# Attention start of an eight-layer block: first group's transposes and copies ahead of the DRAM way, bf16 residues subtracted by TensorE in PSUM, new paces

### What is the reference?

```python
x = x + attn_a(_layernorm(x))      # (a) 16 heads of 8, rms norm of q and k, rope on the last 508 tokens
x = x + ternary_ffn(_layernorm(x)) # (f) sign weights, gelu, layer norm
x = x + attn_b(_layernorm(x))      # (b) rms norm of q and k, biases
x = x + ternary_ffn(_layernorm(x)) # (g)
x = x + ssm(_layernorm(x))         # (s) scan over 512 tokens, 16 states
x = x + fp4_ffn(_layernorm(x))     # (q) blockwise FP4 of x and weights, silu
x = x + attn_c(_layernorm(x))      # (c) biases, head mask
x = x + fp4_ffn(_layernorm(x))     # (r)
```

```python
q = rms_norm(q, w); k = rms_norm(k, w)          # not in (c)
scores = einsum("bqhd,bkhd->bhqk", q, k) / sqrt(8)
out = einsum("bhqk,bkhd->bqhd", softmax(scores), v).reshape(b, s, 128) @ wo.T
```

### Which lines change?

- The transposes of both pairs of group 0 come ahead of everything of the DRAM way, into banks 0 and 1. Pair 0 is copied out by ScalarE, pair 1 by VectorE.
- The DRAM way then goes through bank 2, q first, then k: TensorE multiplies with the identity into PSUM, ScalarE copies part 0 out as bf16, TensorE adds minus part 0 (a matmul with minus the identity) in the same bank, ScalarE copies part 1, TensorE adds minus part 1, ScalarE copies part 2. VectorE's subtractions and the tile res are gone. These steps are merged by planned time with the maxima and the exponentials; the writes to DRAM go q's three, then k's three.
- The semaphore qk_ready is replaced by the engine's own step count.
- PACE, SPARE, SKEW and W_GRID have other figures; LATE shifts the first copies and the splits by layer. They set only where instructions stand in the engines' lists.

```diff
-A_PARTS = A_QT + 1.0
+A_FIRST = A_QT + 0.1
+A_FIRST_TURN = (A_QT + 2.6, A_QT + 3.4)
+A_FIRST_OUT = (A_QT + 3.4, A_QT + 4.2)
+A_SPLIT_TURN, A_SPLIT_LEN = A_QT + 4.2, 3.5
+A_PARTS = A_SPLIT_TURN + 0.7
 A_WRITE = A_PARTS + 0.6
-A_READ = A_PARTS + 5.6
-A_FIRST = A_QT + 0.1
-A_FIRST_TURN = (A_QT + 2.6, A_QT + 3.6)
-A_FIRST_OUT = (A_QT + 3.2, A_QT + 5.7)
-A_MAX, A_MAX_STEP = A_QT + 5.1, 0.66
+A_READ = A_QT + 14.0
+A_MAX, A_MAX_STEP = A_QT + 4.9, 0.66
...
-    for s, j in ((0, 0), (1, 0), (0, 1), (0, 2), (1, 1), (1, 2)):
-        yield A_WRITE + 0.8 * s + 1.5 * j
+    for s, j in ((0, 0), (0, 1), (0, 2), (1, 0), (1, 1), (1, 2)):
+        yield A_WRITE + A_SPLIT_LEN * s + 1.05 * j
...
-    for s in range(2):
-        yield (A_QT, A_KT)[s]
-        pe.wait_ge(k.qk_ready[s].sem, k.qk_ready[s].at(l, 1))
-        for t in range(NT):
-            last = pe.transpose(k.bank(1 + s)[:, t * P:(t + 1) * P], k.qkp[:, t, s, :], k.ident[:, :])
-        last.then_inc(k.qkT_full.sem, 1)
     for pair in range(FIRST_PAIRS):
-        yield A_FIRST_TURN[pair]
-        if pair:
-            pe.wait_ge(k.res_ready.sem, k.res_ready.at(l, 2))
+        yield A_FIRST_TURN[pair] + k.late[l]
+        if pair == 0:
+            pe.wait_ge(k.first_split.sem, k.first_split.at(l, 2))
         for s in range(2):
-            if pair == 0 and s == 0:
-                pe.wait_ge(k.first_split.sem, k.first_split.at(l, 2))
             for t in range(NT):
                 last = pe.transpose(first_bank(k, pair, s)[0:PRODUCTS, t * P:(t + 1) * P], k.first[:, s, t, pair, :],
                                     k.identb[:, :])
         last.then_inc(k.qkT_full.sem, 1)
+
+    def splits():
+        ready = (k.part0_ready, k.part1_ready, k.part2_ready)
+        for s in range(2):
+            yield A_SPLIT_TURN + A_SPLIT_LEN * s + k.late[l]
+            if s:
+                pe.wait_ge(k.part2_ready.sem, k.part2_ready.at(l, s))
+            for t in range(NT):
+                last = pe.matmul(k.bank(2)[:, t * P:(t + 1) * P], k.qkp[:, t, s, :], k.ident[:, :], start=(t == 0),
+                                 stop=False, skip_group_check=True)
+            last.then_inc(k.split_full.sem, 1)
+            for j in range(2):
+                yield A_SPLIT_TURN + A_SPLIT_LEN * s + 1.4 + 1.05 * j + k.late[l]
+                pe.wait_ge(ready[j].sem, ready[j].at(l, s + 1))
+                pe.matmul(k.bank(2), k.minusb[:, :], k.parts[:, s, j, :], start=False, stop=(j == 1),
+                          skip_group_check=True).then_inc(k.split_full.sem, 1)
...
-                if n < GROUP_TILES and n % (2 * NT) == 0:
-                    pe.wait_ge(k.first_out.sem, k.first_out.at(l, 3 * (n // (2 * NT) + 1)))
+                if n < FIRST_PAIRS:
+                    pe.wait_ge(k.first_out[n].sem, k.first_out[n].at(l, 3))
...
-    yield from by_time(maxima(), exponentials(), turned_outputs())
+    yield from by_time(splits(), maxima(), exponentials(), turned_outputs())
...
-    for s in range(2):
-        yield A_PARTS + 0.8 * s
-        act.wait_ge(k.qkT_full.sem, k.qkT_full.at(l, s + 1))
-        act.activation(k.parts[:, s, 0, :], k.bank(1 + s), ACT.Copy).then_inc(k.part0_ready.sem, 1)
-
-    def first_out(pair):
-        yield A_FIRST_OUT[pair]
-        if l == 0 and pair == 0:
-            act.wait_ge(k.qk_set.sem, k.qk_set_at)
-        act.wait_ge(k.qkT_full.sem, k.qkT_full.at(l, 2 + pair + 1))
-        for e in range(2):
-            rows = slice(HALF * e, HALF * e + SLOT)
-            act.activation(k.Q[e][rows, pair, :], first_bank(k, pair, 0)[rows, :], ACT.Copy)\
-                .then_inc(k.first_out.sem, 1)
-            yield A_FIRST_OUT[pair] + 0.5 * (e + 1)
-        act.activation(k.K[0:PRODUCTS, pair, :], first_bank(k, pair, 1)[0:PRODUCTS, :], ACT.Copy)\
-            .then_inc(k.first_out.sem, 1)
-
-    for s in range(2):
-        yield A_PARTS + 1.5 + 2.3 * s
-        act.wait_ge(k.res_ready.sem, k.res_ready.at(l, s + 1))
-        act.activation(k.parts[:, s, 1, :], k.res[:, s, :], ACT.Copy).then_inc(k.part1_ready.sem, 1)
-        yield from first_out(s)
+    yield A_FIRST_OUT[0] + k.late[l]
+    act.wait_ge(k.qkT_full.sem, k.qkT_full.at(l, 1))
+    if l == 0:
+        act.wait_ge(k.qk_set.sem, k.qk_set_at)
+    for n, (into, out) in enumerate(first_moves(k, 0)):
+        if n:
+            yield A_FIRST_OUT[0] + 0.5 * n + k.late[l]
+        act.activation(into, out, ACT.Copy).then_inc(k.first_out[0].sem, 1)
+
+    def parts_out():
+        ready = (k.part0_ready, k.part1_ready, k.part2_ready)
+        for s in range(2):
+            for j in range(3):
+                yield A_PARTS + A_SPLIT_LEN * s + 1.05 * j + k.late[l]
+                act.wait_ge(k.split_full.sem, k.split_full.at(l, 3 * s + j + 1))
+                act.activation(k.parts[:, s, j, :], k.bank(2), ACT.Copy).then_inc(ready[j].sem, 1)
...
-    return k.bank(2 * pair).bitcast(BF16)[:, s * S:(s + 1) * S]
+    return k.bank(pair).bitcast(BF16)[:, s * S:(s + 1) * S]
+
+
+def first_moves(k, pair):
+
+    for e in range(2):
+        rows = slice(HALF * e, HALF * e + SLOT)
+        yield k.Q[e][rows, pair, :], first_bank(k, pair, 0)[rows, :]
+    yield k.K[0:PRODUCTS, pair, :], first_bank(k, pair, 1)[0:PRODUCTS, :]
...
-    for s in range(2):
-        yield A_PARTS + 0.7 + 0.8 * s
-        dve.wait_ge(k.part0_ready.sem, k.part0_ready.at(l, s + 1))
-        dve.tensor_tensor(k.res[:, s, :], k.bank(1 + s), k.parts[:, s, 0, :], ALU.subtract)\
-            .then_inc(k.res_ready.sem, 1)
-    for s in range(2):
-        yield A_PARTS + 2.2 + 0.8 * s
-        dve.wait_ge(k.part1_ready.sem, k.part1_ready.at(l, s + 1))
-        dve.tensor_tensor(k.parts[:, s, 2, :], k.res[:, s, :], k.parts[:, s, 1, :], ALU.subtract)\
-            .then_inc(k.part2_ready.sem, 1)
+    yield A_FIRST_OUT[1]
+    dve.wait_ge(k.qkT_full.sem, k.qkT_full.at(l, 2))
+    if l == 0:
+        dve.wait_ge(k.qk_set.sem, k.qk_set_at)
+    for n, (into, out) in enumerate(first_moves(k, 1)):
+        if n:
+            yield A_FIRST_OUT[1] + 0.6 * n
+        dve.tensor_copy(into, out).then_inc(k.first_out[1].sem, 1)
...
-W_GRID, W_STEP = (65.6, 66.2, 115.4), 0.5
+W_GRID, W_STEP = (69.1, 72.8, 94.6), 0.5
...
+    steps.done(pool.tensor_scalar(k.minusb[:, :], k.ident[:, :], -1.0, None, ALU.mult))
...
-PACE_EARLY_0 = (1.000, 0.963, 1.000, 1.008, 1.000, 0.984, 1.135, 1.019)
-PACE_EARLY_1 = (1.000, 0.974, 1.001, 0.919, 1.085, 1.246, 1.003, 0.825)
-PACE_LATE_0 = (1.000, 1.000, 1.000, 1.031, 1.082, 1.041, 1.000, 1.132)
-PACE_LATE_1 = (1.000, 1.065, 1.000, 1.027, 0.982, 1.039, 0.999, 0.847)
-SPARE_0 = (2.9, 3.4, 3.1, 1.9, -0.7, 1.5, 28.6, -0.7)
-SPARE_1 = (-1.5, 6.8, 2.9, 1.3, -2.9, 1.9, -3.2, 21.7)
-SKEW = 50.5
+PACE_EARLY_0 = (1.000, 1.495, 1.066, 1.008, 1.000, 1.216, 1.135, 1.002)
+PACE_EARLY_1 = (1.109, 0.974, 1.001, 1.249, 0.984, 1.258, 1.003, 0.817)
+PACE_LATE_0 = (1.000, 1.000, 1.000, 1.031, 1.086, 1.037, 1.000, 1.129)
+PACE_LATE_1 = (1.000, 1.066, 1.000, 1.028, 1.031, 1.041, 0.995, 0.839)
+SPARE_0 = (2.0, 0.9, 2.3, 1.8, -1.1, -0.4, 29.0, 4.3)
+SPARE_1 = (-2.3, 7.6, 2.9, 0.1, 0.7, -1.6, -3.4, 26.1)
+LATE_0 = (0.7, 0.0, -3)
+LATE_1 = (-0.4, 0.5, 0.0)
+SKEW = 47.6
```

More of the change, by code:

```diff
@@ L70 @@
 BF16_ONES = 0x3F803F80
-IDENT_SET, GAINS_SET, QK1_SET = 4, {"a": 12, "b": 21, "c": 23}, 19
+IDENT_SET, GAINS_SET, QK1_SET = 5, {"a": 13, "b": 22, "c": 24}, 20
 CS_SET, CENTRING_SET, QK0_SET, F_SUMMED, F_SIGNED, F_SCALED = 1, 3, 6, 9, 13, 14
@@ L572, in exponentials @@
                 .then_inc(k.probs.sem, 1)
-    yield from by_time(max_out(), exponentials())
+    yield from by_time(parts_out(), max_out(), exponentials())
     yield from group_out(3)
@@ L607, in scaled @@
         last = eng.tensor_tensor(pe_order, src.rearrange("p t (h d) -> p t h d", h=H), gg, ALU.mult)
+    steps.done(last)
     if not a.normed:
-        last.then_inc(k.qk_ready[s].sem, 1)
         return
-    steps.done(last)
     yield A_SCALED
@@ L616, in scaled @@
     r = k.rs[:, :].rearrange("p (t s a h) -> p t s a h", t=NT, s=2, a=1)[:, :, s].broadcast_to((P, NT, D, H))
-    last = eng.tensor_tensor(g, g, r, ALU.mult)
-    last.then_inc(k.qk_ready[s].sem, 1)
+    steps.done(eng.tensor_tensor(g, g, r, ALU.mult))
 def first_bank(k, pair, s):
-    return k.bank(2 * pair).bitcast(BF16)[:, s * S:(s + 1) * S]
+    return k.bank(pair).bitcast(BF16)[:, s * S:(s + 1) * S]
[4 more added lines that the diff above has]
+    yield k.K[0:PRODUCTS, pair, :], first_bank(k, pair, 1)[0:PRODUCTS, :]
 def first_split(eng, k, l, s, steps):
@@ L644, in first_split @@
     eng.memset(k.first[:, s, :, :, SLOT:HALF], 1.0)
-    eng.wait_ge(k.qk_ready[s].sem, k.qk_ready[s].at(l, 1))
+    eng.wait_ge(steps.sem, steps.n)
     for e in range(2):
@@ L1536, in batch_tiles @@
     k = Names()
-    k.ident, k.identb, k.half = consts.ident, consts.identb, consts.half
+    k.ident, k.identb, k.minusb, k.half = consts.ident, consts.identb, consts.minusb, consts.half
```

(14 more changed lines are left out.)

### What does the profiler show before the change?

How to read it: one execution, slowest core, us unless ns; L and a number is a source line. 1 busy time by engine, 2 the same in 40 slices (tenths; PEclk the granted TensorE clock), 3 DMA queues, 4 the chain that set the end, 5 groups by cost and what they waited for, 6 DMA issues and landing times.

```text
span 705.5 us, 8604 instructions; the slowest of 8 cores (701.6 to 705.5 us)
## 1 busy us (share of the span) xinstructions
PE 546.0 (77%) x2843; PEld 247.2 (35%) x2843; DVE 549.8 (78%) x1131; ACT 374.9 (53%) x668; POOL 156.8 (22%) x205
## 2 busy tenths in 40 slices
PE   4278976888978897888978967296358999998655
PEld 2123313234323532322524644184214332322325
DVE  4988799776877788786567967998798877773696
ACT  3214756457773576847686443441314677677411
POOL 2720045010041000301014731465310220000011
PEclk9558978999998999999998999599667999999979
DMA  4540001300024000500006000700230023000001
GB/s 92 133 110 1 3 0 62 96 2 1 1 64 93 1 2 1 143 17 0 2 19 223 0 1 2 238 2 4 87 67 2 1 68 91 2 2 0 1 0 31
DMA packets 22892, 29.39 MB, mean 42 GB/s; under 512 B 5280, under 2 KB 19616, under 8 KB 22336
## 3 DMA queue, kind: packets, MB, share of 16 engines
q1 hardware_dynamic: 22848, 28.84, 15.3%
HBM read 18.61 MB, written 10.03 MB: 41 GB/s over the span
## 4 chain that ended last, share of the span: by engine, by line
PE 41%; DVE 40%; issue 9%; ACT 8%; POOL 1%; DMA 1%; SPq 0%; ACTq 0%; DVEq 0%
DVE nm L733 12%; PE ps L474 10%; PE ps L432 8%; PE ps_core L451 8%; DVE ps L1018 3%; ACT work L571 3%; PE ps L392 2%; DVE work L1024 2%; PE ps L803 2%; PE ps L786 2%; DVE work L1086 1%; DVE work L212 1%; DVE work L1095 1%; PE ps L795 1%; PE ps L462 1%
## 5 line engine op out<-in xcount | busy, mean ns | idle before, releaser
L733 DVE TENSOR_REDUCE nm<-ps 128x1 f32<-128x512 f32 x384 | 248.7, 683 | 72.0 <-PE ps L432 70.8
L571 ACT ACTIVATE work<-ps_core 128x512 f32<-128x512 f32 x384 | 217.2, 596 | 99.1 <-PE ps_core L451 97.5
L432 PE MATMUL ps<-K,Q 112*128 112x512 bf16 x384 | 155.5, 413 | 39.7 <-DVE nm L733 36.5
L451 PE MATMUL ps_core<-Q,K 114*128 114x512 bf16 x384 | 148.3, 394 | 18.1 <-ACT work L571 14.7
L474 PE MATMUL ps<-work,vx 128*16 128x512 f32 x768 | 104.3, 615 | 2.9 <-ACT work L571 2.7
L202 POOL TENSOR_SCALAR ln_var<-ln_mv 128x4 f32<-128x4 f32 x22 | 4.3, 194 | 358.0 <-DVE ln_mv L194 316.6
L432 PEld LDWEIGHTS ps<-K,Q 112*128 112x128 bf16 x384 | 37.7, 100 | 131.5 <-DVE nm L733 112.9
L451 PEld LDWEIGHTS ps_core<-Q,K 114*128 114x128 bf16 x384 | 36.6, 98 | 111.2 <-ACT work L571 80.1
L1024 DVE TENSOR_TENSOR_SCAN work<-work,ps 128x512 f32<-128x512 f32 x32 | 39.0, 1219 | 1.0
L552 ACT ACTIVATE maxT<-ps 8x512 bf16<-8x512 bf16 x24 | 14.0, 585 | 38.9 <-PE ps L438 38.9
L987 POOL TENSOR_TENSOR work<-work 128x512 f32<-128x512 f32 x20 | 25.5, 1274 | 22.2 <-DVE work L1024 22.2
(11 more groups left out here) (226 smaller groups left out, 852.6 us busy)
## 6 DMA issues: line engine op xcount, KB each, us to landing
parts<-work SPq DMA_DIRECT2D x12, 384.0 KB, 3.4
work<-c_rows SPq DMA_DIRECT2D x2, 2048.0 KB, 12.3
parts<-work SPq DMA_DIRECT2D x12, 256.0 KB, 2.3
s_csx<-c_rows SPq DMA_DIRECT2D x2, 1536.0 KB, 15.7
Q<-parts SPq DMA_DIRECT2D x12, 192.0 KB, 4.5
K<-parts SPq DMA_DIRECT2D x12, 192.0 KB, 5.3
parts<-work SPq DMA_DIRECT2D x12, 128.0 KB, 1.8
Q<-maxT SPq DMA_DIRECT2D x96, 2.0 KB
```

The source lines that it names most:

```text
L432: pe.matmul(k.bank(f % 2), k.Q[h // HP][0:PRODUCTS, h % HP, t * P:(t + 1) * P], k.K[0:PRODUCTS, h % HP, :], start=True, stop=True).then_in ...
L451: pe.matmul(k.core_bank(n % CORE_BANKS), k.K[0:ROWS, h % HP, kt * P:(kt + 1) * P], k.Q[h // HP][0:ROWS, h % HP, :], start=True, stop=True) ...
L571: act.activation(k.pr[:, u % PROBS, :], k.core_bank(u % CORE_BANKS), ACT.Exp, scale=SOFTMAX_SCALE)\
L733: dve.tensor_reduce(k.nm[:, t, g, place:place + 1], k.bank(max_bank("scores", n)), AX_X, ALU.max)\
```

### How fast was the old version?

| what | value |
|---|---|
| time, median of 3 runs | 709.16 us (708.22 to 709.16) |
| profiled execution, its own time | 707.43 us |
| its span, slowest core (others from 701.6) | 705.5 us |
| TensorE matmuls, busy | 546.0 us (77%), 2843 |
| VectorE, busy | 549.8 us (78%), 1131 |
| ScalarE, busy | 374.9 us (53%), 668 |
| GpSimd, busy | 156.8 us (22%), 205 |
| chain that ended last, by engine | PE 41%, DVE 40%, issue 9%, ACT 8% |

### What was expected?

After each attention start the maxima bound the kernel, TensorE's score matmuls and VectorE's reductions waiting for each other. Sum: 709.2 - 5 (starts) - 2.3 (VectorE) + 2 (TensorE) = 703.9; predicted 704.0 us, range 696.0 to 712.5.

### Did it help?

The kernel needs nearly the same time, 0.5% more.

The change made the kernel slower by half a per cent: 712.09 us (711.44 to 712.79, 4 runs) against 709.03 us, a ratio of 1.005, 95% interval 1.0037 to 1.0063. The forecast was 704.0 us, and a gain.

The account below looks back on a forecast made before the run.

Parts of the forecast that it names:

- The late reads: Attention starts: reads from DRAM start 7.4 us later in the plan; part of the 713 us case, slower given 0.21.
- The new paces I count as nothing: Planned places in the engines' lists: their new figures were given no effect on the time, so zero in the sum.
- the prediction's rival: Attention starts: parts leave singly through one bank, matmuls wait for ScalarE copies, reads late; 1.5 us each, 713 us; slower 0.21.
- The gain of the starts: Six attention starts a core: transposes and copies going first bring the first maximum earlier, -5 us in all.
- a whole start: An attention start counted at its full 1.5 us gain; two such, the other four at a third.
- VectorE's term: VectorE loses 24 subtractions (16.5 us), gets 18 copies (10.7): -5.8 us of work, -2.3 us of time at 40% of the chain.
- forecast 3.6: ScalarE gets 12 part copies and loses 18 others: -3.6 us of work, mostly off the path.
- the +2 us of the sum: TensorE gets 24 matmuls of 512 columns, 9.9 us; 41% of the chain, half in idle time: +2 us.

### Why was the prediction wrong?

**The cause of the outcome.** The change has a gain, and two things take more than it gives. TensorE waits for the read of K from DRAM ahead of the second group's maxima, after which some cores run at the lower clock for a while: with that wait taken out of the changed kernel (group 1 computing group 0's heads over again, so that its scores are not the reference's) the ratio to the kernel before fell from 1.0050 to 0.9978, or 5.1 us. The new paces from the scan on cost 2.6 us: with the old ones put back there the ratio was 1.0014. Each of the two figures is uncertain by some 1.7 us, an estimate from the intervals. With both edits the kernel took 705.72 us, 0.47% faster than before (interval 0.31% to 0.63%). So the two costs, 6.9 us together, turn a gain of 3.3 us into a loss of 3.5. That 705.72 us is near the 704.0 forecast for the change is in part luck, as the terms of the forecast's sum did not come out one by one.

**The late reads were named, but only as a rival: the sum has nothing for them.** This is the first step that failed. The prediction saw that the parts leave one after another through one bank and that the reads start later, gave it 1.5 us a start as what might go wrong (713 us in all, near the 712.09 measured; 0.21 for slower) and kept it out of the sum. At 9 us for six starts that was more than the 5.1 us which taking the wait away gave back; it did not name the clock. The trace of the kernel before could have shown that a wait was due. Attention b of batch 1 in core 4 of that kernel, VectorE's first maximum and then SyncE's issues (the rows of first maxima, here and below, are of windows of 1 us or less and count only what lies in them):

```profile
289.23 1.28 DVE L733 TENSOR_REDUCE nm<-ps 128x1 f32<-128x512 f32 x2
```

```profile
289.72 0.92 SPq L369 DMA_DIRECT2D Q<-parts  x2
291.28 0.77 SPq L369 DMA_DIRECT2D K<-parts  x2
```

and the same in core 4 of the changed kernel, with TensorE's matmuls that needed the data:

```profile
283.80 0.69 DVE L739 TENSOR_REDUCE nm<-ps 128x1 f32<-128x512 f32 x1 [1.30 <-PE ps L441]
...
295.76 2.48 DVE L739 TENSOR_REDUCE nm<-ps 128x1 f32<-128x512 f32 x4 [0.89 <-PE ps L441]
```

```profile
293.40 0.90 SPq L370 DMA_DIRECT2D Q<-parts  x2
294.73 0.77 SPq L370 DMA_DIRECT2D K<-parts  x2
```

```profile
300.28 1.01 PE L441 MATMUL ps<-K,Q 112*128 112x512 bf16 x2 [1.80 <-DMA K<-parts]
```

The first maximum moved 5.4 us ahead (289.2 to 283.8), and the read of K 3.4 us back (291.3 to 294.7). From the one to the other it was 2.1 us, and is 10.9. Sixteen maxima are all that there is to do before that read is needed; VectorE was through with them at 298.2 us, and the matmul that needed the read began at 300.3, 5.5 us after the read was issued. An estimate from the kernel before says the same: 2.1 us, plus the 7.4 us by which the plan moves the reads, plus 5.3 us from issue to landing (the median of K<-parts on its profile's page) are 14.8 us behind the first maximum, and sixteen maxima of 0.683 us last 10.9 at the least. The gain of an earlier start was thus cut off where group 1 begins: in no core of the kernel before did the maxima wait for the reads, in every core of the changed one they did, 0.2 to 3.5 us in all.

**What the wait costs beyond its length is the clock.** In core 4 of the changed kernel TensorE ran at 2.4 GHz until the wait, and then at 1.2 GHz until 313 us; core 0, whose wait there was 0.78 us, kept the higher clock in the same stage, and so did core 7 with a wait of 1.61:

```profile
297.17 0.59 PE L441 MATMUL ps<-K,Q 112*128 112x512 bf16 x2 [0.78 <-DMA K<-parts]
```

Three stretches of core 4 (busy us and instructions of PE, PEld, DVE, ACT, POOL, then the granted clock), and the one of core 0 that answers to the second:

```profile
286.00:299.80 13.80, 11.82 (x69) 4.01 (x68) 8.91 (x16) 9.40 (x18) 0.00 (x0) 1.00 0.60 152
299.80:313.00 13.20, 11.74 (x37) 5.37 (x37) 8.94 (x16) 2.62 (x5) 0.00 (x0) 0.50 0.10 32
313.00:320.00 7.00, 6.55 (x37) 2.00 (x36) 6.21 (x19) 4.80 (x9) 0.87 (x2) 0.97 0.00 0
```

```profile
297.70:310.90 13.20, 10.67 (x54) 4.16 (x53) 11.70 (x22) 5.56 (x10) 0.00 (x0) 1.00 0.11 25
```

In 13.2 us core 4 did 37 matmuls and 16 of VectorE's instructions, core 0 did 54 and 22. Core 1 fell at the same place, behind a wait of 1.34 us; the other six did not. The same place in all eight cores of all eleven profiled kernels: behind 21 waits of 1.3 to 2.1 us the clock fell in 16 cases, between 0.5 us before the wait's end and 2.1 us after it; behind 17 waits of 0.2 to 1.1 us it fell in none, and in none of the 50 traces without a wait there. The ends of the stages lay 4.1 us apart between the cores ahead of this place, and 6.9 and 9.0 us apart at the next two. The Trainium skill tells of such a case in "TensorE: Matmul & The Clock Gate", section "HAM oscillation — how this bites in real kernels": a wait for a DMA lets the clock fall, and the matmuls behind it start slow. The two stretches above agree with that. The time is that of the slowest core, so a fall that hits two cores of eight counts in full. A sum of means cannot show it: in the profiled executions the mean span grew by 1.1 us, the slowest by 5.0. Late reads put alone into the kernel before cost 0.46% (interval 0.31% to 0.61%) with a mean path only 1.9 us longer, because the spread went from 3.9 to 7.6 us.

**"The new paces I count as nothing" was wrong.** This is the second step that failed, a term put at nothing without a reason. Put alone into the kernel before, they cost 0.53% (0.32% to 0.73%). Their mark is batch 0's fp4 feed-forward beside batch 1's scan: 60.6 us before, 65.8 changed, 60.5 with the old paces put back from the scan on. They do nothing but set where instructions stand in the engines' lists. One of them can be followed in the rows: in attention c of batch 0 a shift of -3 us (LATE) puts the making of the parts ahead of the first maximum. TensorE's matmuls in core 0 of the changed kernel:

```profile
492.44 1.95 PE L401 MATMUL ps<-identb,work 128*112 128x128 bf16 x16 [11.00 <-DVE work L670]
494.19 2.02 PE L412 MATMUL ps<-ident,work 128*128 128x128 f32 x8
496.89 0.39 PE L418 MATMUL ps<-work,minusb 128*128 128x512 bf16 x1 [0.69 <-ACT work L545]
497.97 0.39 PE L418 MATMUL ps<-work,minusb 128*128 128x512 bf16 x1 [0.69 <-ACT work L545]
499.05 1.66 PE L412 MATMUL ps<-ident,work 128*128 128x128 f32 x8 [0.69 <-ACT work L545]
500.50 1.06 PE L441 MATMUL ps<-K,Q 112*128 112x512 bf16 x2
```

and ScalarE's last copy of pair 0, for which alone the maxima had to wait:

```profile
494.81 0.60 ACT L537 ACTIVATE K<-ps 112x512 bf16<-112x512 bf16 x1
```

The rows were ready at 495.4 us, and the first score matmul ran at 500.5, behind three waits of TensorE for ScalarE's copies. This is the other half of the prediction's rival (matmuls that wait for copies, ahead of the maxima). The table has this start, and the time that TensorE's granted clock was at its lower level, 1.2 GHz (us, means of the eight cores of one profiled execution; the parts end and begin with batch 0's scan):

| kernel | at 1.2 GHz, first part | at 1.2 GHz, second part | attention c of batch 0, from VectorE's split to the first maximum |
|---|---|---|---|
| before | 74.2 | 70.0 | 5.2 |
| changed | 58.0 | 81.6 | 9.3 |
| kernel before, new paces | 69.9 | 86.6 | 5.5 |
| changed, old paces from the scan on | 59.5 | 74.1 | 6.3 |
| changed, no wait for the first reads | 59.2 | 77.8 | 9.2 |
| changed, no subtraction | 60.0 | 82.9 | 5.9 |
| changed, VectorE subtracts | 72.5 | 84.5 | 7.7 |

With the new paces TensorE is at the lower clock for longer in the second part, in either order. How much of the 2.6 us is the clock and how much the late start was not measured apart.

**The gain of the starts (5 us: two at 1.5 us, four at a third of it) came in four starts and turned into a loss in the fifth.** From VectorE's split to the first maximum the first four starts took 6.5, 7.9, 6.6 and 6.2 us before, and 5.3, 5.7, 4.9 and 4.6 in the changed kernel: 1.2 to 2.2 us less each, about the 1.5 of a whole start and more than a third. The fifth, attention c of batch 0, took 4.1 us more (5.2 to 9.3). In the sixth the other batch's maxima run on, so that it cannot be read this way. Up to the end of batch 0's scan the changed kernel was ahead by 5.0 us. But the new order with the old paces was 3.3 us behind at that point and the new paces with the old order 0.1 ahead: the gain needs both. It goes with the clock: in the first part TensorE was at 1.2 GHz for 58 to 60 us in every kernel that is ahead there by 4 us or more, and for 66 to 78 in the others; which of the two brings the other is not shown. And the 5.0 us were lost in the second part, where the prediction had counted its last two starts as gains.

**VectorE's term held, TensorE's was too small.** VectorE lost 5.0 us of work, forecast 5.8; ScalarE 2.0, forecast 3.6. VectorE's copies took 0.417 us, not ScalarE's 0.595, which would make it 9.0. The other 4 us lie, on balance, in unchanged instructions that took longer, as the 12 casts of the split with 403 ns in place of 273 and the 8 products with a_tables with 892 in place of 689; why they did is not shown. For TensorE the prediction counted 9.9 us for the 24 subtracting matmuls (394 ns each in core 0, 9.4 us) and overlooked that q and k now come by a matmul with the identity: 15.9 us, where the transposes took 8.7. With the subtraction left out (q and k transposed, one bank copied out three times) the kernel took 705.90 us, ratio 0.9978 (0.9948 to 1.0009), though waits for K stayed. So TensorE's added work, with the waits that it brings, has a price too, against the +2 us of the sum: 5.7 us on the mean path. Of these, 3.4 are in the second part, and the start of attention c is 3.4 us shorter there (9.3 to 5.9): that points to its place ahead of the maxima more than to its busy time, though the two were not taken apart. It cannot simply be handed back: with the subtraction on VectorE again, in the new order and paces, the kernel took 712.99 us, ratio 1.0072 (1.0056 to 1.0088), with hardly a wait for K. That kernel was no longer ahead in the first part by 5.0 us but by 0.9.

**What stays open.** With both main costs taken out, the second part is still 3.5 us longer than before (290.7 against 287.2), 3.2 of it in batch 1's first fp4 (56.7 against 53.5), beside which attention c of batch 0 now starts. The same 3 us show with the new order and the old paces (56.9), so they come with the order. The start of attention c is 1.0 us longer there than before (6.2 against 5.2). That TensorE's added work makes the rest is argued, not shown. A variant meant to send the parts earlier did not bring the read of K forward (709.87 us, ratio 1.0009, interval 0.9989 to 1.0029, and why it was that fast is open), so a changed kernel with its full work and early reads was not measured.

### What carries over to other kernels?

When a start is moved ahead, follow every stream that feeds the same loop: the one that was not moved (here the read from DRAM, 2.1 us behind the first maximum before and 10.9 after) becomes the wait. Look also at what stands ahead of the loop's first step in an engine's list: a chain that waits for another engine there holds up rows that are ready (5 us here). Where the time is that of the slowest core, price an idle gap of TensorE by the clock that may follow it, not by its length, and look at all cores, not at one. Treat planned positions in the engines' lists as part of the change and try them apart from it: put the old ones back stage by stage.

### What did the runs show of the hardware?

- A gap of 1.8 us on TensorE, with busy stretches around it, was followed by 13 us at 1.2 GHz in two kernels (299.8 to 313.0 us, and 141 to 154 us), while a gap of 0.78 us at the first of these places was not, nor one of 1.61 us, though one of 1.34 us was. So the length of the gap alone does not decide.
- Four matmuls of a 128x128 f32 tile with the identity stand in the trace as eight and take 1.05 us; four transposes of tiles of the same size take 0.60 us. Core 5 in the changed kernel and in the kernel before, with the matmul behind each:

```profile
287.37 1.05 PE L412 MATMUL ps<-ident,work 128*128 128x128 f32 x8
288.26 0.38 PE L441 MATMUL ps<-K,Q 112*128 112x512 bf16 x1
```

```profile
282.46 0.60 PE L398 MATMUL ps<-ident,work 128*128 128x128 f32 x4
282.90 0.38 PE L451 MATMUL ps_core<-Q,K 114*128 114x512 bf16 x1
```

The Trainium skill, "TensorE: Matmul & The Clock Gate", section "Terms", names a transpose mode of trn2, "4× faster for FP32"; here the transposes were 1.75 times as fast by their whole length (1.05 over 0.60) and twice as fast by the start of the matmul behind them (0.89 over 0.44 us), and the measurement decides.

- VectorE copied 48x512 bf16 out of PSUM in 417 ns, ScalarE in 589 (groups by shape of the changed kernel):

```profile
L537 ACT ACTIVATE Q<-ps 48x512 bf16<-48x512 bf16 x12 | 7.1, 589 | 30.1 <-PE ps L401 29.9
...
L732 DVE COPY Q<-ps 48x512 bf16<-48x512 bf16 x12 | 5.0, 417 | 6.9 <-PE ps L401 6.7
```
